# Two alternating pairs of PSUM banks for the second FFN layer's sums, with unrolled chunks

**Trace summary.** The page is one execution under the profiler, slowest core; times in us unless marked ns, Lnnn a source line. Parts: engine busy times, 40 slices in busy tenths (PEclk is TensorE's granted clock), DMA queues, the critical chain, the costliest instruction groups (busy, mean ns, idle before and its releaser), DMA issues. The chain is left out here.

```text
span 2505.1 us, 48104 instructions
## 1 busy us (share of the span) xinstructions
PE 2440.9 (97%) x15932; PEld 2044.1 (82%) x15932; DVE 1732.7 (69%) x4242; ACT 1545.3 (62%) x2531; POOL 467.8 (19%) x330
## 2 busy tenths in 40 slices
PE   7999999999999999999999999999999999999999
PEld 6865454888888888888888888888878888889888
DVE  6778987676666566777777777777777666566663
ACT  5525667556777777655555555555555677777773
POOL 0042000002323322320101011011001232332230
PEclk9999999999999999999999999999999999999999
DMA  4064340000211211100000000000000120220210
GB/s 169 1 160 78 53 86 3 34 35 17 60 51 26 60 52 24 39 21 1 22 2 21 21 0 21 1 21 21 0 34 1 43 60 17 60 60 19 57 34 26
DMA packets 102841, 94.57 MB, mean 38 GB/s; under 512 B 87056, under 2 KB 92048, under 8 KB 99344
## 3 DMA queue, kind: packets, MB, share of 16 engines
q1 hardware_dynamic: 101648, 92.49, 14.8%
q0 software_dynamic: 1024, 0.13, 0.0%
HBM read 60.89 MB, written 10.49 MB: 28 GB/s over the span
## 5 line engine op out<-in xcount | busy, mean ns | idle before, releaser
L439 PEld LDWEIGHTS ps<-w,hid 128*128 128x128 f32 x5376 | 698.8, 190 | 70.2 <-DVE rb L561 23.2
L439 PE MATMUL ps<-w,hid 128*128 128x256 f32 x5376 | 719.9, 284 | 13.1 <-DVE rb L561 10.9
L382 PE MATMUL ps<-xT,w 128*128 (+1 forms) x2688 | 700.6, 396 | 2.8 <-ACT xT L465 2.8
L650 DVE TENSOR_TENSOR hid<-gel,hid 128x512 fp32r<-128x512 f32 x448 | 355.8, 798 | 430.8 <-ACT hid L515 423.6
L382 PEld LDWEIGHTS ps<-xT,w 128*128 128x128 f32 x2688 | 477.3, 190 | 81.2 <-issue 4.1
L509 ACT ACTIVATE gel<-ps,b 128x512 f32<-128x512 f32 x448 | 304.4, 682 | 341.4 <-issue 325.0
L749 POOL TENSOR_TENSOR xb<-xn,rows 128x1024 f32 (+1 forms) x40 | 166.5, 4162 | 639.9 <-DVE xn L622 639.9
L515 ACT ACTIVATE hid<-gel 128x512 fp32r<-128x512 f32 x448 | 273.0, 622 | 0.0
L1048 PE MATMUL ps<-pT,v_sb 128*128 128x512 f32 (+3 forms) x1152 | 260.8, 357 | 1.9 <-DVE pT L1172 1.9
L1022 PE MATMUL ps<-k_sb,q_sb 128*128 128x512 f32 (+3 forms) x1152 | 252.0, 352 | 0.6 <-DVE q_sb L1190 0.5
L1161 DVE TENSOR_REDUCE negmax<-ps 128x1 f32<-128x128 f32 (+7 forms) x256 | 192.6, 753 | 76.3 <-PE ps L1025 75.1
(11 more groups left out here) (157 smaller groups left out, 2993.2 us busy)
## 6 DMA issues: line engine op xcount, KB each, us to landing
wraw<-in_wffn SPq DMA_DIRECT2D x12, 2048.0 KB, 8.0
wraw<-in_w_a SPq DMA_DIRECT2D x8, 1280.0 KB, 5.5
qk_dram<-rope_hl SPq DMA_DIRECT2D x16, 512.0 KB, 3.6
xT<-qk_dram SPq DMA_DIRECT2D x48, 128.0 KB, 5.4
x<-in_x SPq DMA_DIRECT2D x4, 512.0 KB, 9.8
xb<-in_wffn SPq DMA_DIRECT2D x2, 1024.0 KB, 8.9
rot<-in_rot SPq DMA_DIRECT2D x1, 2048.0 KB, 15.3
xb<-in_wffn SPq DMA_DIRECT2D x1, 2048.0 KB, 15.2
```

Of the source, the lines that this page charges most:

```text
L382: last = nc.tensor.matmul(ps[:, HPS + j % 4, :], w[par][:, wp, 0, k * HIDDEN + j * PART:k * HIDDEN + (j + 1) * PART], xT[:, xp, k, bass.ds ...
L439: last = nc.tensor.matmul(y_ps[:, t, :], hid[:, hp, j % 4, t * PART:(t + 1) * PART], w[par][:, wp, 1, j * DIM:(j + 1) * DIM], start=j == 0 ...
L650: nc.vector.tensor_tensor(hid[:, 1, j % 4, :], gel[:, j % 4, :], hid[:, 0, j % 4, :].bitcast(f32), ALU.subtract).then_inc(low_done, 1)
```

**Old kernel.**

| | us |
|---|---|
| median of 3 runs (lowest to highest) | 2514.48 (2505.81 to 2515.28) |
| profiled execution, time | 2506.93 |
| profiled execution, span | 2505.1 |
| TensorE matmul busy | 2440.9 (97%) |
| TensorE weight load busy | 2044.1 (82%) |
| VectorE busy | 1732.7 (69%) |
| ScalarE busy | 1545.3 (62%) |
| GpSimd busy | 467.8 (19%) |

**Reference program.**

```python
x = x + 0.5 * L0_ffn(layernorm(x))      # one block, hidden width 1024
x = x + L0_attn(layernorm(x))           # 16 heads of 16, RoPE, causal
x = x + 0.5 * L0_ffn(layernorm(x))      # one block
x = x + 0.5 * L1_ffn(layernorm(x))      # six blocks
x = x + L1_attn(layernorm(x))           # 16 heads of 128, 4 key/value heads, causal
x = x + 0.5 * L1_ffn(layernorm(x))      # six blocks

def L1_ffn(x):
    for i in range(6):
        x = gelu(x @ W1[i].T + B1[i]) @ W2[i].T + B2[i] + x
        if i < 5: x = layernorm(x) * LN_G[i] + LN_B[i]
    return x
```

**Change tried.** In blocks of kind "inner" and "final" (all of the six-block networks), the sums of chunks 0 and 2 go to the banks TPS and those of chunks 1 and 3 to YPS. A chunk's first second-layer matmul therefore waits for the read-out of the chunk two back, not one back. Where TensorE still turns an input in a phase's opening chunks, the turn of chunk 0 goes into YPS, and three new waits keep turns and sums apart. The loop over chunks is gone on TensorE and VectorE, so that the bank is known when the program is built; the outer loop over pairs of blocks stays.

```diff
-        y_ps = ps[:, YPS:YPS + 2, :].rearrange("p b (t e) -> p (b t) e", e=DIM)
+        def y_banks(at):
+            return TPS if at[5] in ("inner", "final") and at[2] % 2 == 0 else YPS
+
+        def y_view(at):
+            return ps[:, y_banks(at):y_banks(at) + 2, :].rearrange("p b (t e) -> p (b t) e", e=DIM)
...
                 if entry:
                     return
+                if apart == CHUNKS:
+                    return
                 with engine.Fori(apart, CHUNKS) as c:
...
+        TURNED_BEFORE = {phase(2).g0 + 1: phase(2).s0, phase(3).g0 + 1: phase(3).s0 - 1,
+                         phase(3).g0 + 2: phase(3).s0}
+        def turn_banks(p, c):
+            return YPS if p.l1 and c == 0 else TPS
...
                 if opening and c == 1 and j == LAG:
+                    if p.k == 3:
+                        pe.wait_ge(y_free, 2 * g)
                     pe_transpose_chunk(pe, p.s0 - 1)
...
             if opening and c == 0:
-                pe_transpose_chunk(pe, p.s0 - 2)
+                pe_transpose_chunk(pe, p.s0 - 2, turn_banks(p, c))
             if prev is not None and prev[5] != "final" and not crossed(prev):
-                pe_transpose_chunk(pe, prev[1])
+                pe_transpose_chunk(pe, prev[1], turn_banks(p, c) if isinstance(blk, int) and blk == 0 else TPS)
...
         def pe_second(pe, at, j):
+            y_ps = y_view(at)
             pe.wait_ge(low_done, HT * g + j + 1)
+            if j == 0 and isinstance(g, int) and g in TURNED_BEFORE:
+                pe.wait_ge(aff_done, TURNED_BEFORE[g])
             for t in range(TPC):
                 if j == 0 and t % 2 == 0:
-                    wait(pe, y_free, 2 * g - 1 + t // 2)
+                    wait(pe, y_free, 2 * (g - (2 if kind in ("inner", "final") else 1)) + 1 + t // 2)
...
         def dve_take(dve, p, at):
+            y_ps = y_view(at)
...
-                walk(p, dve, lambda at, prev, older: dve_step(dve, p, at, prev, older), 2)
+                walk(p, dve, lambda at, prev, older: dve_step(dve, p, at, prev, older), CHUNKS)
...
-                walk(p, pe, lambda at, prev, older: pe_step(pe, p, at, prev))
+                walk(p, pe, lambda at, prev, older: pe_step(pe, p, at, prev), CHUNKS)
```

More of the change, by code:

```diff
@@ L528, in act_step @@
                 if first_block(p, at) and (c, j) in ((0, HT), (1, 5)):
-                    act_affine(act, p.s0 - EARLY + c, EARLY + c, 0)
+                    act_affine(act, p.s0 - EARLY + c, EARLY + c, 0, turn_banks(p, c))
                 if j == 2 and crossed(older):
@@ L536, in act_step @@
                 elif j == HT and prev is not None and prev[5] != "final":
-                    act_affine(act, prev[1], prev[2], prev[3] + 1 if prev[5] == "inner" else 0)
+                    act_affine(act, prev[1], prev[2], prev[3] + 1 if prev[5] == "inner" else 0,
+                               turn_banks(p, c) if isinstance(blk, int) and blk == 0 else TPS)
         NORM_LINKS = 14
```

**Outcome.** Run time went down by 0.67%.

| | before | after |
|---|---|---|
| median of 6 runs (lowest to highest), us | 2514.88 (2505.81 to 2519.45) | 2497.72 (2488.70 to 2513.04) |
| ratio after / before, 95% interval | | 0.9933 [0.9904, 0.9962] |
| profiled execution, span, us | 2505.1 | 2497.0 |

The kernel became 0.67% faster, about 17 us, with an interval of 0.38% to 0.96%. The runs of one kernel spread by up to 24 us, in step with the mean granted TensorE clock, which differs from run to run (the changed kernel took 2488.7 us at a clock of 0.998 and 2513.0 us at 0.984). Runs at the same clock lie closer together: at 0.998 the changed kernel took 2488.70 and 2490.28 us, and three runs of the kernel before, from the larger set of 25 that stands under Experiments, took 2505.31 to 2507.16 us. Their means differ by 16.6 us.

What follows compares the result with a forecast made beforehand. The prediction took TensorE to bound the six-block networks; 10.9 us of stalls and 4 us of late loads, together 15 us, less 2 and 2 us taken back, gave -11 us, from 2514.5 to 2503 us, between 2492 and 2514 us.

Steps and rivals of the forecast that it cites:

- What bounds the kernel there: In the six-block networks TensorE sets the pace: 2.83 us per hidden tile, about 22.6 us per chunk of eight.
- The eleven stalls: TensorE idle at a chunk's first second-layer matmul until VectorE reads out the banks; removing them was to save 10.9 us.
- The forty times that only TensorE's weight load was late: Chunk boundaries where only the weight load waited for the read-out; 0.1 us each, 4 us together to be saved.
- 4 us taken back for waits that move and for the opening chunks: 2 us lost to late VectorE holding TensorE at low halves, 2 us to opening chunks with shared banks and three new waits.
- VectorE's lateness would hold TensorE elsewhere: In the six-block networks, late VectorE can next hold TensorE at a low half of the hidden tile; 2 us taken back.
- Unrolling saves TensorE nothing: No gain from unrolling the chunk loops, as TensorE's timeline crosses chunk boundaries without a gap of its own.
- unlikely bad case: Some 16 added chunk bodies each stall TensorE 1.7 us on issue: 27 us more, about 2530 us; slower had chance 0.10.
- the sum of -11 us: Whole kernel: 15 us saved from stalls and late loads, less 4 us taken back, from 2514.5 to 2503 us.
- the likeliest class named, within 0.5%: Kernel time within 0.5% of before, chance 0.48; faster by over 0.5% had 0.42, slower 0.10.

**Why the prediction had the way right and the size short.**

The main cause of the measured gain is that TensorE no longer waits for VectorE to read out the chunk before. With that one wait put back, and all else of the change kept, the two six-block networks took 1082.2 us instead of 1067.4, against 1081.6 before. Those networks account for 14.2 us of the gain.

- **What bounds the kernel there: held.** TensorE's beat is 2.83 us for a hidden tile before and after; apart from the places where a network opens, only the first second-layer matmul of a chunk was late.
- **The eleven stalls, put at 10.9 us: a little more.** The 10.9 us was idle time. By intervals between starts in excess of 2.83 us the eleven come to 12.6 us (0.81 to 2.04 us each, one of 0.32). All eleven went.
- **The forty times that only TensorE's weight load was late, put at 0.1 us each and 4 us together: about 5 us.** The late load shows up as 0.1 us in one interval and often again in the next, 61 intervals in all, some of them right behind a stall, and the changed kernel keeps ten of them.
- **4 us taken back for waits that move and for the opening chunks: right in size by luck, wrong in make-up.** What came back is about 4.5 us: 2.6 us at two jumps of TensorE over its longer loop body (1.17 and 1.46), 1.1 us at one wait on a low half (the low part of the GELU's result, which VectorE makes), and 0.7 us at a transpose, both where the second network opens. The statement that VectorE's lateness would hold TensorE elsewhere hardly came true: with GpSimd's operations cut short in the changed kernel, which takes most of that lateness away, the networks took 0.7 us less.
- **"Unrolling saves TensorE nothing": true in the networks, where it cost something.** The prediction had the longer code only as its unlikely bad case, 1.7 us at each of 16 added chunk bodies, 27 us. Straight code ran without a gap at any of them in the networks; only the two jumps back cost, 2.6 us, and they vanish when TensorE's outer loop is unrolled too.
- **The cause of the lateness was not looked for.** The prediction said that VectorE is late and stopped there. VectorE's low half is held while GpSimd's residual operations run: the low halves that lasted over 0.9 us in place of 0.69 ended 0.55 us after a GpSimd operation. That was behind nine of the eleven stalls: shortening those operations in the kernel before left two stalls and took 9.6 us off the networks.

So the sum of -11 us was 3 us short of the 14.2 us that the trace shows: 1.7 us of it in the stalls, about 1 in the late loads and about 1 in intervals that changed by a few tenths, less the 0.5 us that came back beyond the 4. The measured median is 17 us down, with an interval of 9.6 to 24 us; 2503 us had been forecast and 2497.72 measured, and the likeliest class named, within 0.5%, was missed by the 0.67%. At the same granted clock of 0.998 the difference of the means is 16.6 us (two runs against three), which fits the 14.2 us and 2.4 us more.

These 2.4 us lie at the very start, which the prediction put at nothing: the first second-layer matmul comes at 21.49 us instead of 23.92. TensorE's first wait there ended 1.5 us earlier (9.64 against 11.12). The relaxed wait is not the reason, as with it put back the matmul still came at 21.73. With the chunk loops kept and GpSimd's operations shortened it came at 24.04. So the lead goes with the rest of the change; what in it brings the lead stays open, with one trace of each kernel.

**What to carry to other kernels.**

A wait of about a microsecond that shows up at many chunks is best priced from intervals between starts, not from idle time, and then followed one step further back: the engine that releases it may itself be held by a third. A second buffer makes such lateness harmless as long as the late engine has slack elsewhere; taking away its cause, here by cutting GpSimd's operations short so that most of the residual is left out, won two thirds of the same time (9.6 of 14.2 us). When a loop is unrolled for the sake of fixed addresses, look at what is left of the outer loop: its body may have become long enough that the jump back shows.

**What the runs showed of the hardware.**

- A VectorE operation on two SBUF operands that was issued while a GpSimd operation ran ended 0.55 us after GpSimd's end, whatever was left of the latter: 1.45 and 1.71 us in place of 0.69, and up to 4.26 us for two. All 19 such single operations over 0.9 us long in the kernel before, and all 38 in the changed one, ended 0.53 to 0.56 us after a GpSimd operation.
- TensorE's jump back over a body of 2304 matmuls and weight loads left it idle for 0.90 and 1.19 us; over half that body no such gap is seen.
- The granted clock differs between executions of one program on one core: ten runs of the kernel with the wait put back took 2504.1 us at 0.998 to 2521.7 at 0.989, about 1.9 us for 0.001 of the clock. That is more than many changes are worth, so stretches at full clock were the better measure here.
